# A cross-attention and mixture-of-experts kernel: prologue, first step and tail arranged anew, and another order of blocks

**Profile.** One profiled execution on the slowest core, in us unless ns is written; L12 is line 12 of the kernel. 1 busy time (PEld: TensorE's weight loads), 2 busy tenths in 40 slices (PEclk: granted clock), 3 DMA queues, 4 the chain that ended last, 5 costly groups with the idle time before them and its releaser, 6 DMA issues.

```text
span 1242.1 us, 29625 instructions
## 1 busy us (share of the span) xinstructions
PE 1179.0 (95%) x10176; PEld 1101.6 (89%) x10176; DVE 1040.1 (84%) x3625; ACT 736.6 (59%) x1733; POOL 540.5 (44%) x477
## 2 busy tenths in 40 slices
PE   3699999999999999999999999999999999999997
PEld 2599999999999899999999999999999999999986
DVE  3688888898888898888898888889888889888875
ACT  2566556666556666556666556666556666555652
POOL 3154444444444444444444444444444444444332
PEclk9699999999999999999999999999999999999998
DMA  5000000000000000000000000000000000000000
GB/s 162 12 13 21 21 22 2 21 22 21 22 21 5 18 22 21 22 22 10 13 22 21 22 21 10 13 22 21 21 21 14 9 22 22 21 21 10 2 10 17
DMA packets 28227, 25.84 MB, mean 21 GB/s; under 512 B 6640, under 2 KB 27536, under 8 KB 28080
## 3 DMA queue, kind: packets, MB, share of 16 engines
q1 hardware_dynamic: 27744, 23.83, 5.9%
q0 software_dynamic: 336, 0.14, 0.2%
HBM read 15.57 MB, written 8.39 MB: 19 GB/s over the span
## 4 chain that ended last, share of the span: by engine, by line
PE 89%; ACT 3%; issue 3%; DVE 2%; POOL 1%; DMA 1%; ACTq 0%; POOLq 0%; DVEq 0%
PE up_ps L275 11%; PE up_ps L277 9%; PE up_ps L276 9%; PE down_ps L275 8%; PE attn_ps L385 7%; PE attn_ps L371 7%; PE down_ps L277 7%; PE down_ps L276 7%; PE attn_ps L275 4%; PE attn_ps L276 4%; PE attn_ps L277 4%; PE attn_ps L357 2%; PE attn_ps L324 2%; PE attn_ps L336 1%; PE attn_ps L359 1%
## 5 line engine op out<-in xcount | busy, mean ns | idle before, releaser
L1194 POOL TENSOR_TENSOR hid_lo<-relu,hid_hi 128x512 fp32r<-128x512 f32 x192 | 246.5, 1284 | 307.0 <-DVE hid_hi L998 307.0
L275 PE MATMUL down_ps<-down_hi,hid_hi 128*128 128x256 f32 x768 | 229.2, 298 | 14.7 <-issue 12.5
L1013 DVE SCALAR_TENSOR_TENSOR acc<-down_ps,route_w,acc 128x256 f32<-128x256 f32 x512 | 221.7, 475 | 10.1 <-PE down_ps L277 2.0
L275 PE MATMUL up_ps<-x_hi,up_hi 128*128 128x256 f32 x768 | 228.5, 298 | 1.4 <-ACT x_hi L660 1.2
L631 ACT ACTIVATE probs<-masked,neg_max,q_scale 128x333 f32<-128x333 f32 x256 | 168.9, 661 | 94.4 <-DVE neg_max L853 94.4
L277 PE MATMUL down_ps<-down_hi,hid_lo 128*128 128x256 f32 x768 | 216.3, 282 | 0.0
L276 PE MATMUL down_ps<-down_lo,hid_hi 128*128 128x256 f32 x768 | 215.9, 281 | 0.0
L277 PE MATMUL up_ps<-x_hi,up_lo 128*128 128x256 f32 x768 | 214.8, 280 | 0.0
L276 PE MATMUL up_ps<-x_lo,up_hi 128*128 128x256 f32 x768 | 214.6, 279 | 0.0
L275 PEld LDWEIGHTS down_ps<-down_hi,hid_hi 128*128 128x128 f32 x768 | 144.9, 189 | 28.0 <-issue 28.0
L1151 POOL TENSOR_TENSOR k_scale<-k_norm,minus_half 111x8 f32<-111x8 f32 x64 | 84.5, 1322 | 167.7 <-DVE k_norm L816 167.7
(11 more groups left out here) (152 smaller groups left out, 2771.6 us busy)
## 6 DMA issues: line engine op xcount, KB each, us to landing
out<-acc SPq DMA_DIRECT2D x32, 256.0 KB, 2.1
x_first<-in_x SPq DMA_DIRECT2D x16, 256.0 KB, 2.8
w_stage<-in_x SPq DMA_DIRECT2D x16, 256.0 KB, 2.7
up_stage<-in_up_t SPq DMA_DIRECT2D x1, 1536.0 KB, 12.5
down_stage<-in_down_t SPq DMA_DIRECT2D x1, 1536.0 KB, 15.3
c_first<-in_ctx SPq DMA_DIRECT2D x16, 77.0 KB
w_stage<-in_ctx SPq DMA_DIRECT2D x16, 77.0 KB
mask_in<-in_mask SPq DMA_DIRECT2D x32, 9.6 KB, 2.5
```

The lines of the kernel that those rows point to most:

```text
L275: nc.tensor.matmul(out_ap, s_hi, m_hi, start=first, stop=False)
L1013: nc.vector.scalar_tensor_tensor(acc[:, t, :], down_ps[:, (e + 1) % 2, t * D:(t + 1) * D], route_w[:, t, e:e + 1], acc[:, t, :], ALU.mult, ...
L1194: nc.gpsimd.tensor_tensor(hid_lo[:, p % HID_RING, :], relu2[:, p % 2, :], hid_hi[:, p % HID_RING, :], ALU.subtract).then_inc(hid_lo_done, 1)
```

**Old kernel.**

| | before |
|---|---|
| time, median of 3 runs | 1245.44 us (1244.72 to 1245.54) |
| the profiled execution | 1244.63 us, span 1242.1 us |
| TensorE busy | 1179.0 us, 95% |
| VectorE busy | 1040.1 us, 84% |
| ScalarE busy | 736.6 us, 59% |
| GpSimd busy | 540.5 us, 44% |
| first sample of x landed | 3.6 us |
| one masking of scores (VectorE, 256 in all) | 0.50 us |
| one exponential (ScalarE, 128x333) | 0.66 us, 0.18 to 0.19 more for the read of its sum |
| first matmul of projections | 20.35 us, then 0.43 us each up to 25.78 us, 0.23 us each later |

**Task.**

```python
xn = layernorm(ctx, ln_x_g, ln_x_b)
ln = layernorm(layernorm_plain(x), ln_l_g, ln_l_b)
q = ln @ W_q
k, v = split(concat([xn @ W_kv, ln @ W_kv], axis=1))
qn, kn = rmsnorm(q, q_gamma) * SCALE, rmsnorm(k, k_gamma)
sim = where(full_mask, einsum('bhid,bhjd->bhij', qn, kn), neg)
x = x + (softmax(sim) @ v) @ W_out + b_out
h = layernorm_plain(x)
scores = sigmoid(h @ gate_weight.T)         # grouped top-2 of 8, with weights cw
routed = einsum('tei,ehi,te->th', relu(h @ up)**2, down, cw)
shared = relu(h @ shared_up.T)**2 @ shared_down.T
out = x + routed + shared
```

**Modification.** The vectors (gains, biases, gammas) come packed in one transfer, on the queue of the large loads; the two broadcast rows have a semaphore of their own. Key and value weights load first, and up waits for them. Each weight is split when it lands, up by columns in four pieces, down by rows in four pieces with the low half on GpSimd. The second sample is loaded, and its statistics taken, in the prologue. Transposes of the identity, whose result nobody reads, are put at three places of TensorE's list. In every step one cast of hidden (`high(1)`) moves ahead of two maskings, one copy of transposed probabilities ahead of an exponential, and one hidden block ahead of another such copy. The last step has its own order without the parts for a following sample, the tail's blocks are ordered anew, and the last store is made in two halves.

```diff
+        QUART = 4
+        WARM = 20
+        WQ, WKV, WOUT = slice(0, D), slice(D, 3 * D), slice(3 * D, 4 * D)
+        UP_COLS = [slice(i * F * P // QUART, (i + 1) * F * P // QUART) for i in range(QUART)]
+        DOWN_ROWS = [slice(i * F // QUART, (i + 1) * F // QUART) for i in range(QUART)]
...
             load(0)
+            sp.dma_start(vec[:], vectors).then_inc(vectors_in, DMA)
+            sp.dma_start(w_stage[:, :, WKV], w_kv.rearrange("(k p) n -> p k n", p=P)).then_inc(kv_in, DMA)
+            sp.dma_start(w_stage[:, :, WQ], w_q.rearrange("(k p) n -> p k n", p=P)).then_inc(q_in, DMA)
             load_mask(0)
-            sp.dma_start(w_stage[:, :, 0:D], w_q.rearrange("(k p) n -> p k n", p=P)).then_inc(weights_in, DMA)
-            sp.dma_start(w_stage[:, :, D:3 * D], w_kv.rearrange("(k p) n -> p k n", p=P)).then_inc(weights_in, DMA)
-            sp.dma_start(w_stage[:, :, 3 * D:4 * D], w_out.rearrange("(k p) n -> p k n", p=P)).then_inc(weights_in, DMA)
-            sp.dma_start(gate_stage[:], gate_t.rearrange("(k p) n -> p k n", p=P)).then_inc(weights_in, DMA)
+            sp.dma_start(gate_stage[:], gate_t.rearrange("(k p) n -> p k n", p=P)).then_inc(gate_in, DMA)
+            sp.wait_ge(kv_in, DMA)
             sp.dma_start(up_stage[:], up_t.rearrange("(k p) n -> p k n", p=P)).then_inc(up_in, DMA)
+            sp.dma_start(w_stage[:, :, WOUT], w_out.rearrange("(k p) n -> p k n", p=P)).then_inc(out_in, DMA)
+            load(1)
             sp.dma_start(down_stage[:], down_t.rearrange("(f p) n -> p f n", p=P)).then_inc(down_in, DMA)
-            load(1)
             load_mask(1)
...
             store(B - 2)
-            store(B - 1)
-            sp.wait_ge(stored, B * DMA)
+            last = out[B - 1].rearrange("(t p) d -> p t d", p=P)
+            for t in range(T):
+                sp.wait_ge(acc_done, (B - 1) * ACC + ACC - T + t + 1)
+                sp.dma_start(last[:, t, :], acc[:, t, :]).then_inc(stored, DMA)
+            sp.wait_ge(stored, (B - 1 + T) * DMA)
...
+            def keep_warm(n):
+                for i in range(n):
+                    nc.tensor.transpose(down_ps[:, 0, 0:P], ident[:], ident[:])
...
                     pe.wait_ge(relu_done, b * PAIRS)
+                if b == 0 and t == 0:
+                    pe.wait_ge(w_lo_done, 3)
                 pe.wait_ge(at_hi_done, b * T + t + 1)
                 pe.wait_ge(at_lo_done, b * T + t + 1)
                 for k in range(FT):
...
             def down_shared(b, t, first):
+                if first and t == 0:
+                    pe.wait_ge(down_lo_done, QUART)
                 if t == 0:
                     pe.wait_ge(hid_hi_done, b * PAIRS + SP_PAIRS)
                     pe.wait_ge(hid_lo_done, b * PAIRS + SP_PAIRS)
...
@@ -524,9 +542,23 @@
                 transpose_probs(b, 5)
                 transpose_probs(b, 6)
                 ffn("up", 5)
+                if not following:
+                    transpose_probs(b, 7)
+                    spread_inverse(b, following)
+                    for pair in range(4):
+                        probs_times_v(b, pair)
+                    ffn("down", 2)
+                    ffn("down", 3)
+                    project_out(b, 0, following)
+                    project_out(b, 1, following)
+                    ffn("down", 4)
+                    ffn("down", 5)
+                    transpose_x2(b)
+                    ffn("down", 6)
+                    ffn("down", 7)
+                    return
                 ffn("down", 2)
-                if following:
-                    transpose_ln(b + 1, experts)
+                transpose_ln(b + 1, experts)
                 ffn("down", 3)
                 transpose_probs(b, 7)
                 ffn("down", 4)
@@ -536,47 +568,47 @@
                 probs_times_v(b, 2)
                 probs_times_v(b, 3)
                 ffn("down", 5)
-                if following:
-                    project_kv(b + 1, 1)
-                    project_kv(b + 1, 2)
+                project_kv(b + 1, 1)
+                project_kv(b + 1, 2)
                 project_out(b, 0, following)
                 project_out(b, 1, following)
-                if following:
-                    project_kv(b + 1, 0)
-                    project_q(b + 1)
+                project_kv(b + 1, 0)
+                project_q(b + 1)
                 ffn("down", 6)
                 ffn("down", 7)
                 transpose_x2(b)
 
 
             pe.wait_ge(consts, 1)
+            keep_warm(WARM)
             transpose_ln(0, False)
+            keep_warm(WARM)
             pe.wait_ge(w_lo_done, 1)
             project_kv(0, 1)
             project_kv(0, 2)
             project_kv(0, 0)
+            pe.wait_ge(w_lo_done, 2)
             project_q(0)
+            keep_warm(WARM)
             steps(step)
             up(B - 1, 0, False, False)
             router(B - 1)
             up(B - 1, 1, False, False)
             up(B - 1, 2, False)
+            up(B - 1, 3, False)
             for t in range(T):
                 down_shared(B - 1, t, False)
-            up(B - 1, 3, False)
+            up(B - 1, 4, False)
             down_expert(B - 1, 0, False)
             down_expert(B - 1, 1, False)
-            up(B - 1, 4, False)
-            down_expert(B - 1, 2, False)
-            down_expert(B - 1, 3, False)
             up(B - 1, 5, False)
-            for e in range(4, E):
+            for e in range(2, E):
                 down_expert(B - 1, e, False)
 
 
         @block.scalar
         def _(act):
-            def split_hi(n, dst, src):
+            def split_hi(dst, src):
                 nc.scalar.activation(dst, src, ACT.Copy).then_inc(w_hi_done, 1)
 
             def ln_full(b, first):
...
@@ -679,15 +711,12 @@
                 first = isinstance(b, int) and b == 0
                 f, f_first = b - 1, isinstance(b, int) and b == 1
                 ffn = (lambda p: hidden(f, p, f_first)) if experts else (lambda p: None)
-                if first:
-
-                    act.wait_ge(up_in, DMA)
-                    split_hi(1, up_hi[:], up_stage[:])
                 k_high(b, first)
                 ffn(0)
                 if first:
                     act.wait_ge(down_in, DMA)
-                    split_hi(2, down_hi[:], down_stage[:])
+                    for rows in DOWN_ROWS:
+                        split_hi(down_hi[:, rows, :], down_stage[:, rows, :])
                 if experts:
                     router_exp(f, f_first)
                 ffn(1)
@@ -697,8 +726,8 @@
                 softmax(b, 2, first)
                 softmax(b, 3, first)
                 ffn(3)
+                pt_out(b, 0, first)
                 softmax(b, 4, first)
-                pt_out(b, 0, first)
                 pt_out(b, 1, first)
                 pt_out(b, 2, first)
                 softmax(b, 5, first)
@@ -708,8 +737,8 @@
                 softmax(b, 7, first)
                 pt_out(b, 4, first)
                 pt_out(b, 5, first)
+                ffn(5)
                 pt_out(b, 6, first)
-                ffn(5)
                 if following:
                     ln_full(b + 1, False)
                 pt_out(b, 7, first)
@@ -723,15 +752,25 @@
                     q_out(b + 1, False)
                 x2_high(b, first)
 
-            act.wait_ge(weights_in, 4 * DMA)
+            act.wait_ge(kv_in, DMA)
+            split_hi(w_hi[:, :, WKV], w_stage[:, :, WKV])
+            act.wait_ge(vectors_in, DMA)
+            ln_full(0, True)
+            act.wait_ge(q_in, DMA)
+            split_hi(w_hi[:, :, WQ], w_stage[:, :, WQ])
+            act.wait_ge(gate_in, DMA)
             nc.scalar.activation(gate_parts[:, :, 0:E], gate_stage[:], ACT.Copy)
-            split_hi(0, w_hi[:], w_stage[:])
-            act.wait_ge(vectors_in, 10 * DMA)
-            ln_full(0, True)
-            for part in range(2):
-                k_squares(0, part, True)
-                v_out(0, part, True)
+            k_squares(0, 0, True)
+            act.wait_ge(out_in, DMA)
+            split_hi(w_hi[:, :, WOUT], w_stage[:, :, WOUT])
+            v_out(0, 0, True)
+            act.wait_ge(up_in, DMA)
+            split_hi(up_hi[:, :, UP_COLS[0]], up_stage[:, :, UP_COLS[0]])
+            k_squares(0, 1, True)
+            v_out(0, 1, True)
             q_out(0, True)
+            for cols in UP_COLS[1:]:
+                split_hi(up_hi[:, :, cols], up_stage[:, :, cols])
             steps(step)
             hidden(B - 1, 0, False)
...
@@ -1017,6 +1056,11 @@
             def split_lo(dst, src, hi):
                 nc.vector.tensor_tensor(dst, src, hi, ALU.subtract).then_inc(w_lo_done, 1)
 
+            def up_parts(*parts):
+                for i in parts:
+                    dve.wait_ge(w_hi_done, 4 + i)
+                    split_lo(up_lo[:, :, UP_COLS[i]], up_stage[:, :, UP_COLS[i]], up_hi[:, :, UP_COLS[i]])
+
             def step(b, experts, following):
                 first = isinstance(b, int) and b == 0
```

(128 more changed lines are left out.)

**Estimate beforehand.** TensorE was taken to set the pace through the steps, waiting at the head for transfers and VectorE, at the end for short chains of other engines. 1245.4 - 15 (head) - 16 (steps) - 5 (tail) = 1209 us, range 1200 to 1222.

**Outcome.** Change in run time: -2.4%.

| | before | after |
|---|---|---|
| time, median of 4 runs | 1245.09 us | 1215.06 us (1213.53 to 1215.86) |
| ratio | | 0.9757 (95% interval 0.974 to 0.9774) |
| span of the profiled execution | 1242.1 us | 1213.6 us |
| TensorE busy | 1179.0 us, 95% | 1186.6 us, 98% |

The account below looks back on a forecast made before the run.

Parts of the forecast that it names:

- 15 us for the head: Head, before the loop: one vectors' transfer, splits in pieces, idle-time transposes and moved low splits together save 15 us.
- 16 for the steps: Loop steps: removing two waits of TensorE saves 16 us, counted from 19 as some may become waits elsewhere.
- 5 for the tail: End of the kernel: expert blocks moved into TensorE's gaps fill idle time and should hold the clock, 5 us.
- 11.2 us for the low half of the hidden activations: Loop: TensorE's wait over 29 steps for hidden's second low half, removed by casting two masks earlier.
- 8.1 us for a copy of transposed probabilities: Loop: TensorE's wait for a copy that stood behind a 0.67 us exponential, removed by putting the copy ahead.
- the price of the late three quarters of up's low split: Head: up's 4.0 us low split stays, three quarters before the second half of the masks; only about 3.5 us won.
- Eight us for the vectors: Head: with one transfer of vectors and x normalized without it, first projections start about 8 us earlier.
- three for pieces and clock: Head: transposes in idle stretches and splits in pieces give some 3 us, as projections ran at half clock.
- The way to the other side: Loop: earlier cast delays masks 2 and 3, later maxima the exponentials; 1.5 us a step, 1271 us; slower: chance 0.02.

**Why the prediction was right in sum, and which of its steps failed.**

The main cause of the outcome is the order of three blocks inside the loop: with these three moves alone the kernel took 1229.3 us against 1245.7, 16.3 of the 30 us. The new tail is worth 3.2 us by the medians and 4.5 to 4.7 by the traces; the rest, some 10 us, is the head. The forecast was 1209 us with a range of 1200 to 1222, and 1215.1 was measured; it came from 15 us for the head, 16 for the steps and 5 for the tail, where the trace has 10.2, 13.8 and 4.5. Parts of the span are counted from start to start of the block that multiplies probabilities by values (the values block), which occurs once a step.

**The steps: the sum was nearly right, its reasoning was not.** The prediction priced two waits of TensorE apart, 11.2 us for the low half of the hidden activations and 8.1 us for a copy of transposed probabilities, each to be taken off by the block that moves for it. With the cast moved alone the kernel gained 2.2 us, and the wait at the copy grew from 0.28 to 0.67 us a step. With the copy moved alone nothing measurable was gained (ratio 0.9991, interval 0.998 to 1.0003), and with both 4.0 us, because TensorE then stood 0.36 us a step at the transposes for the next sample, held by a relu that ScalarE had behind a copy. Only with that relu's block ahead of the copy too did the gain come. The waits were not two costs but one slack of 0.67 us a step between TensorE and the other engines' lists, which each single move hands on to the next place. The prediction did not give the third move a part in it, and with the other two made it is worth 12 us. So it was luck that the total of 16 us, cut from 19 for waits that might turn up elsewhere, was close: all three moves were in the change, and the wait that did turn up, 0.15 to 0.2 us a step at those transposes, is 4 to 5 us.

**The head: 15 us forecast, 10.2 measured.** The step that failed is the price of the late three quarters of up's low split, "about 3.5 us are won". They were costed at VectorE's own rate. From the high part of the queries, written first behind the projections, to the values block of step 0 the changed kernel needs 24.5 us against 25.7, so 1.2 us are won. In the trace the three pieces took 5.9 us, the last two of them 2.57 and 2.55, where a piece takes 0.95, beside a low split of down that the change had put on GpSimd for the same time; and the negation of maxima of 128x4 elements took 1.19 instead of 0.17 us. With GpSimd's split held until the maskings were over, the kernel took 1209.2 us, 5.9 less; a piece took 0.95 us, and the stretch from the queries to the values block 20.2 us. The Trainium skill, "SBUF — State Buffer", section "SBUF: two separate sides", says that VectorE and GpSimd have one pair of ports in common, which a VectorE operation with two SBUF inputs and a GpSimd operation that reads SBUF lock against each other. By that rule both splits should lengthen, as both have two such inputs; the trace agrees (951 to 1751 ns and 1836 to 2367 ns on average, as they take turns by whole operations). Two inputs are not needed for it in these traces: with GpSimd's split held back, a copy of 128x256 elements on VectorE, with one input, took 1.74 us beside it, and 0.29 where GpSimd was idle. So GpSimd's split cost VectorE time in both places, and the gain is that in the second one nothing on the chain to the values block waited for it.

The rest of the missing 4.8 us: the parts named in the forecast make 14.5 and not 15 us; the projections were over 10.3 us earlier instead of 11; and 1.2 us lie between steps 0 and 1 (37.09 us against 35.88), where the granted clock from 50 to 60 us was 0.83. With the same head and the old tail it was 1.00 there, and the interval 35.77 us, though TensorE had waited the same 1.0 us shortly before. Of the four profiles with the changed head, in two of which one thing in it is altered, two show the fall (37.1 and 37.2 us) and two do not (35.8); of the five with the old head none does. So the change does not bring it each time; whether it makes it more likely stays open.

**The parts of the head that held.** Eight us for the vectors and three for pieces and clock were forecast, and the high part of the queries is written from 18.49 us instead of 28.77, 10.3 us earlier. The first projection came 7.7 us earlier, but not for the vectors alone: with one transfer of vectors and nothing else it came 4.3 us earlier, and the kernel gained 3.6 us, since the whole weights' split had been hidden behind the vectors. The other 3.4 came with key and value weights loaded first and split by themselves, which no run parts. The transposes that nobody reads are worth 3.2 us by the medians and 2.3 by the start of step 0's values block; without them the projections ran at 0.43 us each for 4 us.

**The tail: 5 us forecast, 4.5 measured.** The gaps were filled as forecast. With the old tail behind the new head and loop, TensorE waited 3.3 us ahead of the shared blocks and 2.1 us for later hidden pairs; with the new tail it waits 0.4 us ahead of the shared blocks and not for the later pairs, and 0.9 us for VectorE's accumulations instead. Of the 4.7 us between the two, 1.8 lie between the values blocks of the last two steps and 2.9 behind. The clock did not hold, as the prediction had it: in its lowest stretch of 10 us it was 0.83 instead of 0.69. But it was 0.83 with the old tail behind the new head and loop too, and that tail then took 76.6 us, against 76.4 at 0.69 in the kernel before. So the gain is filled waits and not the clock. The part of the halved store was not measured by itself.

**The way to the other side** was that the earlier cast would hold up the maskings and cost 1.5 us a step. The step became 0.48 us shorter; with the cast alone no wait on VectorE's maskings appeared.

**What to carry to other kernels.**

When the saturated engine has several short waits in a loop, don't add up their prices: ask, for each block moved, which wait is next when that engine arrives earlier, and follow the other engine's list to it. A move that brings nothing alone may be the last one missing.

Work handed to an engine that looks idle is free only where the engine beside it isn't slowed by it. Here the place of GpSimd's work, not its amount, cost 4 to 6 us, and one wait gave them back.

**What the runs showed of the hardware that I had not expected.**

- VectorE and GpSimd together: subtractions of 128x768 float32 elements took 951 ns (VectorE) and 1836 ns (GpSimd) apart. When they met they took turns by whole operations, a pair of pieces in about 2.5 us, so that each piece that waited for its turn took 2.5 to 2.6 us. An operation on 128x4 elements that met such a piece took 1.19 us instead of 0.17, and a copy with one input 1.74 instead of 0.29.
- The clock between steps 0 and 1 falls in some executions and not in others with the same head: 0.83 granted from 50 to 60 us in the changed kernel's profile, 1.00 in that with the old tail, for 37.09 and 35.77 us. A difference of about 1.3 us between two profiles can be this alone.
- A higher clock can be worth nothing: the old tail took 76.6 us at 0.83 and 76.4 at 0.69 in its lowest stretch, since TensorE waited for other engines in it.
- A wait can hide in busy time: the transposes' mean rose from 272 to 286 ns and their busy time by 4.3 us with no idle time booked, and only the weight loads' line named the relu that they waited for.
